# A two-pass window-attention stack: the loop over the four groups of a layer written out on all engines

### Which function is being tuned?

```python
x = x + recurrent(layernorm(x))
x = x + stack(layernorm(x))            # six layers, below
x = x + full_attention(layernorm(x))   # 16 heads of 64
x = x + stack(layernorm(x))            # the same six layers again

def stack(x):
    for i in range(6):
        x = attn_layer(shift_tokens(x), ...) + x
        x = ffn_layer(shift_tokens(x), ...) + x
    return x

def attn_layer(x, Wqkv, qs, ksc, Wo):
    q, k, v = split(x @ Wqkv, 3)           # 16 heads of 64
    q, k = l2norm(q) * qs, l2norm(k) * ksc
    q, k = rotary(q), rotary(k)
    # windows of 32 tokens; each query sees its own window and the one before
    sim = einsum('bhwie,bhwje->bhwij', bq, bk2) * 8.0
    attn = softmax(where(mask, -max, sim))
    return einsum('bhwij,bhwje->bhwie', attn, bv2) @ Wo

def ffn_layer(x, g, bln, W1, b1, W2, b2):
    a, gate = split(layernorm(x) * g + bln @ W1 + b1, 2)   # 128 -> 2 x 341
    return a * gelu(gate) @ W2 + b2
```

### What was edited?

On TensorE, ScalarE, VectorE and GpSimd the loop over the groups becomes a loop of Python, so that the code of a layer holds its four turns one after the other and only the loop over the layers stays on the chip. Inside a turn g is then a constant, while `layer` is still a register; `turn` and `step` still depend on it. `add_ff` gets one more call of `settle`, which increments a semaphore on VectorE.

```diff
         with pe.Fori(0, DEPTH) as layer:
-            with pe.Fori(0, NG) as g:
+            for g in range(NG):
                 tensor_turn(pe, base + layer * NG + g, layer * NG + g, layer, g)
...
         with act.Fori(0, DEPTH) as layer:
-            with act.Fori(0, NG) as g:
+            for g in range(NG):
                 scalar_turn(act, base + layer * NG + g, layer * NG + g, g)
...
         with v.Fori(0, DEPTH) as layer:
-            with v.Fori(0, NG) as g:
+            for g in range(NG):
                 vector_turn(v, base + layer * NG + g, layer * NG + g, g)
...
     def add_ff(v, turn, group, layer, read):
         y_ps.wait(v, turn, 0)
         xf_sb.wait(v, read, 0)
+        settle(v)
...
         with pool.Fori(0, DEPTH) as layer:
-            with pool.Fori(0, NG) as g:
+            for g in range(NG):
                 gpsimd_turn(pool, base + layer * NG + g, layer, g)
```

### Where does the old version spend its time?

How to read it: one execution, slowest core, us unless ns; L and a number is a source line. 1 busy time by engine, 2 the same in 40 slices (tenths; PEclk the granted TensorE clock), 3 DMA queues, 4 the chain that set the end, 5 groups by cost and what they waited for, 6 DMA issues and landing times. The chain is left out here.

```text
span 6120.7 us, 192502 instructions
## 1 busy us (share of the span) xinstructions
PE 5271.9 (86%) x74748; PEld 3741.6 (61%) x74748; DVE 4318.1 (71%) x5879; ACT 3676.7 (60%) x6911; POOL 3447.1 (56%) x1966
## 2 busy tenths in 40 slices
PE   3788888888888859999999999987888888888888
PEld 1455555555555547777777777765555555555555
DVE  4666666666666568888888888886666666666665
ACT  2455555555555447777777777764555555555554
POOL 0777877877877721021020120117887787787776
PEclk8899999999999979999999999998999999999999
DMA  0222222222222200000000000002222222222222
GB/s 28 64 58 71 61 64 61 71 58 67 61 71 55 63 12 3 1 3 3 1 3 3 1 3 1 1 26 63 60 66 57 73 59 64 61 71 61 65 60 64
DMA packets 192483, 265.53 MB, mean 43 GB/s; under 512 B 55570, under 2 KB 83256, under 8 KB 191416
## 3 DMA queue, kind: packets, MB, share of 16 engines
q1 hardware_dynamic: 191672, 253.24, 16.2%
HBM read 46.53 MB, written 1.05 MB: 8 GB/s over the span
## 5 line engine op out<-in xcount | busy, mean ns | idle before, releaser
L1293 POOL TENSOR_TENSOR f_qk<-f_prod 128x1024 f32<-128x1024 f32 x392 | 921.1, 2371 | 644.4 <-DVE f_prod L1150 644.3
L1303 POOL TENSOR_TENSOR f_stat<-f_stat,minus_half 128x16 f32<-128x16 f32 x392 | 1149.0, 2931 | 71.9 <-POOL f_stat L1300 71.9
L766 PE MATMUL ps<-f_wqkv,f_xs 128*128 128x512 f32 x2368 | 1105.6, 604 | 22.7 <-ACT f_xs L979 16.3
L1150 DVE TENSOR_TENSOR f_prod<-ps,f_tab 128x2048 f32<-128x2048 f32 x392 | 880.0, 2286 | 334.3 <-POOL f_tab L1277 287.4
L1778 DVE TENSOR_REDUCE b_mx<-ps 128x1 f32<-128x512 f32 x1028 | 684.9, 687 | 189.3 <-PE ps L1507 183.1
L1654 ACT ACTIVATE b_p_hi<-ps 128x512 fp32r<-128x512 f32 x1024 | 614.4, 601 | 282.0 <-PE ps L1515 270.1
L1307 POOL TENSOR_TENSOR f_qk<-f_qk,f_stat 128x1024 f32<-128x1024 f32 x392 | 746.0, 1903 | 65.6 <-issue 65.6
L1857 POOL TENSOR_TENSOR b_both<-b_qkv 128x1024 f32<-128x1024 f32 x36 | 68.3, 1896 | 1240.5 <-ACT b_qkv L1639 1240.5
L1773 DVE TENSOR_TENSOR b_p_lo<-ps,b_p_hi 128x512 fp32r<-128x512 f32 x1024 | 684.1, 682 | 55.1 <-ACT b_p_hi L1654 50.5
L1515 PE MATMUL ps<-ident,b_pr 128*128 128x128 f32 x4096 | 637.1, 278 | 87.3 <-DVE b_p_lo L1773 65.2
L1671 ACT ACTIVATE b_pr<-ps,b_nm 128x512 f32<-128x512 f32 x1024 | 699.5, 689 | 0.0
(11 more groups left out here) (194 smaller groups left out, 10052.5 us busy)
## 6 DMA issues: line engine op xcount, KB each, us to landing
f_vbd<-f_vtok SPq DMA_DIRECT2D x1176, 128.0 KB
f_vbd<-f_vtok SPq DMA_DIRECT2D x784, 64.0 KB
f_wqkv<-in_Wqkv SPq DMA_DIRECT2D x42, 512.0 KB, 3.8
f_wo<-in_Wo SPq DMA_DIRECT2D x14, 512.0 KB, 4.1
f_w<-in_W SPq DMA_DIRECT2D x14, 341.0 KB
f_tabs<-in_tabs SPq DMA_DIRECT2D x2, 2048.0 KB
f_w<-in_W SPq DMA_DIRECT2D x28, 64.0 KB
b_w<-in_b_Wkv SPq DMA_DIRECT2D x18, 64.0 KB, 2.1
```

The lines of the kernel that those rows point to most:

```text
L766: last = pe.matmul(dst[:, 512 * half:512 * half + 512], xs[:, j * P:(j + 1) * P], w, start=True, stop=True)
L1150: v.tensor_tensor(prod[u][:], src.unsqueeze(2).broadcast_to([P, H, 2, DH]), tab[j % 2][:, u].unsqueeze(1).broadcast_to([P, H, 2, DH]), ALU ...
L1293: pool.tensor_tensor(qk[j % 2][u][:].rearrange("p h (s c) -> p h s c", s=2), plain, swapped, ALU.add) \
L1303: pool.tensor_tensor(st, st, minus_half[:, 0:H], ALU.pow).then_inc(rinv.sem, 1)
```

### What were the times without the change?

| | before |
|---|---|
| median of 3 runs | 6122.76 us |
| profiled execution, its own time | 6122.47 us |
| its span | 6120.7 us |
| mean granted TensorE clock | 0.973 |
| TensorE busy (matmul) | 5271.9 us, 86% |
| VectorE busy | 4318.1 us, 71% |
| ScalarE busy | 3676.7 us, 60% |
| GpSimd busy | 3447.1 us, 56% |
| instructions in the record | 192502 |
| instruction queues (q8, q14) | 11.29 MB and 1.00 MB |

### What was predicted before the run?

The prediction took TensorE to bound the kernel where the change acts; of 135 us of its waits for instructions some 30 us would go from 6122.76 us, giving 6092 us, range 6020 to 6150.

### Did it help?

Slower: a run takes 0.68% more time than it did.

The change made the kernel slower: 6164.97 us, the median of 4 runs (6155.74 to 6174.09), against 6123.15 us; the ratio is 1.0068 (95% interval 1.005 to 1.0085), so about 42 us were lost where 31 us of gain were forecast.

A forecast was written before the change was run, and what follows sets the result against it.

The forecast's parts named there:

- 36 loop ends fewer: On every engine, 36 of 48 loop ends go; in the first stack they show as no gap of TensorE.
- The reading of the instruction queues: Queues moved 12.29 MB for 192502 instructions, 64 bytes each, so loops refetch everything and straight code fetches no more.
- 30 of 135 us to go: TensorE's waits for its own instructions in both stacks, 135 us together, were expected to lose some 30 us.
- its own other case: If TensorE's gaps come with every so many bytes, not from the restart after each jump, they stay.
- TensorE's waits for ScalarE and VectorE: Waits of TensorE for these two engines, said to have the same causes after the change.
- The way to the other side: Gaps fall inside TensorE's dense runs more often: 1.6 us more in 48 turns, 77 us, 6200 us; chance of slower 0.23.
- The 2.52 us of register work before add_ff: VectorE's register work each turn before L1227, held hidden because the reduction after it still waits 0.80 us for the scores.
- The added semaphore increment: One more increment in the path of VectorE's L1227, said to cost nothing visible.

### Why was the prediction wrong?

The kernel took 6164.97 us where 6092 us were predicted, outside 6020 to 6150, and slower where a gain was held likelier. The main cause is instruction supply: the engines start late where their next instructions are still being fetched. It has two halves that were run one by one. Written out on TensorE alone the groups cost 14 us (ratio 1.0023), on the other three engines alone 15 us (1.0025), and together, in the change, 42 us (1.0068).

**The half on ScalarE, VectorE and GpSimd: the jump that is left became dear.** The prediction counted 36 loop ends fewer and put the 12 that stay at nothing, as in the looped code. That step failed. The first instruction of a new layer starts about 1.5 to 3 us late on ScalarE and VectorE, ten times in the kernel (waits of 13.1 us in 5 cases on ScalarE and 10.8 us in 4 on VectorE in the first stack, none before). At each of these jumps the next sequencer record comes 2.3 to 3.7 us after the branch, on GpSimd too, in place of 0.3 us or less, and at the one looked at closely an instruction queue starts to move as the branch ends. With these engines written out by groups the turn after a late start lasts 81.3 us, the others 79.4 us; with two layers a pass there are 4 late starts in place of 10 and the kernel is 9 us faster, with intervals that overlap; written out whole there is none, and it takes 6075.64 us against 6119.51. Between these three engines by groups and the same three written out whole lie 60 us, of which the 10 late starts make some 20. Counted in the trace, sequencer records too, the code of a pass grew. A record is taken as 64 bytes: with all four engines written out whole q8 moved 10.04 MB for TensorE's 155236 records.

```
            one pass before (a turn)      one pass after (a layer)
ScalarE     162 instructions, 10 KB       605 instructions, 39 KB
VectorE     130 instructions,  8 KB       459 instructions, 29 KB
GpSimd      104 instructions,  7 KB       381 instructions, 24 KB
```

**The reading of the instruction queues failed with it.** The prediction divided 12.29 MB by 192502 records, found 64 bytes, and held that loops refetch everything, so that straight code could cost no more. The agreement was a coincidence of sums. At 64 bytes each TensorE's 157110 records make 10.06 MB, where q8, its queue, moved 11.29, and the 35392 of the other engines make 2.27 MB, where q14 moved 1.00. Queue q14 moved 2.65 MB as soon as the three engines were written out by groups, and 1.00 MB with TensorE alone written out: the small loops had been served from what was already on the engine. The Trainium skill (Runtime: NRT & Kernel Launch, Instruction fetch mechanics) says that most engines hold 32 KiB of instructions in 16 KiB blocks, and that a taken branch whose target is not in the current two pages has to fetch it before execution goes on. By that rule a pass of 10 KB jumps back for nothing and one of 39 KB does not, and this case's trace agrees, with late starts of 1.5 to 3 us. VectorE and GpSimd, with 29 and 24 KB, show that a pass need not exceed 32 KiB to jump out of reach. On GpSimd the 2.6 to 3.4 us are covered by work and by a wait for VectorE, and no late start comes of them.

**The half on TensorE: the sum of the waits for issue stayed, their price rose.** The prediction expected 30 of 135 us to go. They measured 131.8 us, so its own other case, waits that come with every so many bytes, was the true one: every such wait over 0.5 us ends 2.0 to 3.5 us after q8 began to move its latest block of 16 KB, all 108 in the kernel before and all 102 after. The prediction then priced every such wait alike, and held that TensorE's waits for ScalarE and VectorE would keep their causes. That step failed too. In the looped code the waits for instructions stand at the same places of each turn (scores at tile 1, attention at tile 3, in the second stack also a transpose), and in the written-out code they wander through the turn. The attention's waits for VectorE's products grew from 5.9 to 37.0 us in the two stacks. Over the 24 turns of each stack all of TensorE's waits together grew by 30 us and its busy time by 10, while the turns took 38 us more (1919.9 and 1916.3 us where they took 1899.0 and 1899.2). How much a place costs was shown with the loops kept and 128 semaphore increments, 8 KB of instructions, put ahead of TensorE's loop: the first stack took 54.6 us longer. Its waits of all kinds grew by 20 us and its matmuls ran 29 us longer, as stretches at 1.2 GHz went from 37.5 to 136.5 us (granted clock 0.96 in place of 0.99), while the second stack, its code moved by 16 KB, kept its places and its time (1895.1 against 1899.2 us). With the other three engines free of loops, writing TensorE out cost the most, 54 us (6129.4 against 6075.64 us).

**The way to the other side was half seen.** It was said that without a fixed phase the gaps might fall worse, but as one more gap of 1.6 us a turn and 6200 us. In the change's own trace the sum of such gaps is no larger (131.8 us); there are dearer ones.

**What held.** The 2.52 us of register work before add_ff were hidden: VectorE's wait there fell from 60.4 to 40.8 us a stack, and nothing came of it. The added semaphore increment shows nowhere.

**What stays open.** The two halves alone make about 29 us of 42; whether the other 13 us come of both together is not shown, as they lie within the noise of the three ratios. The low clock has a part in it: over the 24 turns of each stack, stretches at 1.2 GHz add up to 89 us before and 109 us after. An estimate from that: if TensorE did half the work in them, 20 us more of them cost at most 10 us. Nor is it shown what gives the 1 us a turn of the three engines written out whole. That it is register work is concluded by exclusion.

### What carries over to other kernels?

Writing a loop out by halves can make the jump that is left dear, as its target is no longer at hand. Before doing it, count the instructions of the new pass, and watch the bytes of the instruction queues, which tell whether a loop was fetched anew. On the engine with the most instructions (TensorE here, whose code is fetched anew either way) look at where in a pass the waits for issue stand, not at their sum, as moving the code by a few KB can cost more than the loop did. Here the best of the kernels tried keeps TensorE's loops and writes the other three engines out whole (6075.64 us).

### What did the runs show of the hardware that was not expected?

- The place of TensorE's waits for instructions follows the address of the code: moved by 128 instructions (8 KB) they come elsewhere, moved by 256 (16 KB) they come where they were. Each was seen once, in one of the two stacks. The Trainium skill (Runtime: NRT & Kernel Launch, Instruction fetch mechanics) gives blocks of 16 KiB, 256 instructions, for the refill, which fits; it calls the cost of crossing a block mostly hidden, and here 2.8 us of a 79.5 us turn are seen as waits in the kernel before, mostly 1 to 2 us each, in or near runs of 128 small matmuls.
- 128 semaphore increments on TensorE took 14 us, about 0.11 us each.
- With TensorE's code moved by 8 KB the granted clock fell from 2.4 to 1.2 GHz once in nearly every turn of the first stack, 22 times from 250 to 2100 us, where it fell 11 times before. In the turn looked at closely TensorE had been busy for 4.22 of the 6 us from 510 to 516, with a wait of 1.33 us in them and one of 1.84 us at their end, and the clock fell at 516.4. The matmuls of the 24 turns took 29 us longer: waits that meet cost more than their length.
- With 24 turns written out on three engines, the layer a constant there, a turn was 1 us shorter (78.5 against 79.5 us, TensorE looped in both). The engines' busy times stayed the same within 5 us of some thousands, so the gain is in none of them.
- A jump to a new layer cost the sequencer 2.3 to 3.7 us on all three engines, for passes of 24 to 39 KB, where a pass of 7 to 10 KB cost it 0.3 us or less. At 849.4 and 853.3 us, where ScalarE's and VectorE's branches of one such jump end, q14 began a packet of 8 KB each time.
